# Normalised tiles 9 to 16 transposed by DMA, halo columns in a tile of their own

## The edit

Tiles 9 to 16 are no longer transposed on PE and copied from PSUM. SyncE issues eight DMA transposes of 128x128 bf16 for each of them, from `lnb` to `lnT`, on the queue that also loads `x`, and two semaphores (one for each `lnb` buffer) count them. ACT's normalisation of tile 11 and later waits for the DMA transposes of the tile two before; tiles 9 and 10 still wait for PE. The first use at `gs` 16, and the reuse of the `lnb` memory by `dt`, wait for all of them. The three halo columns move from the head of each row of `lnT` to a tile `halo`, so that a row of `lnT` is 2,048 columns (4,096 bytes) instead of 2,052, and every column offset into it is 4 lower.

```diff
-LW = 2052
+LW = 2048
+    sb("halo", [128, 32], BF16, R2 + 32768)
@@ sp
+                if i >= 14:
+                    sp_transpose(s, i - 5)
...
             for t in range(5):
                 sp_reload(s, t)
+                sp_transpose(s, 12 + t)
...
+        def sp_transpose(s, i):
+            s.wait_ge(S["lnb_act"], i + 1)
+            for k in range(8):
+                s.dma_start_transpose(out=lnT[:, k, 128 * (i - 1):128 * i],
+                                      in_=lnb[i % 2][:, 128 * k:128 * (k + 1)]).then_inc(TD[i % 2], 16)
@@ pe
-                if 9 <= 8 + gs <= 16:
-                    pe_ln_transpose(t, 8 + gs)
@@ mix_group
-                ins = t.matmul(PS[q % 4][:, 0:n], win[slot][:, 128 * k:128 * (k + 1)], lnT[:, k, c0:c0 + n],
+                ins = t.matmul(PS[q % 4][:, 0:n], win[slot][:, 128 * k:128 * (k + 1)],
+                               lnT[:, k, c0:c0 + n] if n == 512 else halo[:, k, 1:4],
@@ pe_xs, gs == 16
-                    t.wait_ge(S["tev_act"], 9)
-                    t.wait_ge(S["tev_ve"], 8)
+                    t.wait_ge(TD[0], 512)
+                    t.wait_ge(TD[1], 512)
@@ dve, in the loop over gs
-                if 9 <= 8 + gs <= 16 and (8 + gs) % 2 == 1:
-                    evac_ln(8 + gs)
@@ dve_dt
-            v.wait_ge(S["tr_pe"], 17)
+            v.wait_ge(TD[0], 512)
+            v.wait_ge(TD[1], 512)
@@ act, norm_x
-                if i >= 2:
+                if i >= 11:
+                    s.wait_ge(TD[i % 2], 128 * ((i - 9) // 2))
+                elif i >= 2:
                     s.wait_ge(S["tr_pe"], i - 1)
@@ act, in the loop over gs
-                if 9 <= 8 + gs <= 16 and (8 + gs) % 2 == 0:
-                    evac_ln(8 + gs)
```

More of the change, by code:

```diff
@@ L89 @@
     "mix_pe", "mix_act", "cv_tap", "cv_ve", "xc_act", "xp_pe", "pz_ve", "dt_ve",
-    "sp_pe", "ex_act", "sp_act", "ya_ve",
+    "td0", "td1", "sp_pe", "ex_act", "sp_act", "ya_ve",
     "op_pe", "bn1_ve", "rs2_pl", "t_ve", "bn2_ve", "rs3_pl", "ln2_act", "tp_pe", "lt_act",
@@ L209, in build @@
     lnT = T["lnT"][:].rearrange("p (k w) -> p k w", w=LW)
+    halo = T["halo"][:].rearrange("p (k w) -> p k w", w=4)
     yv = T["y"][:].rearrange("p (c w) -> p c w", w=TOK)
@@ L334, in build @@
         SL = [S[f"sl{i}"] for i in range(3)]
+        TD = [S["td0"], S["td1"]]
         SX = [S[f"sx{i}"] for i in range(5)]
@@ L676, in pe_start @@
             t.wait_ge(S["tev_ve"], 2)
-            mix_group(t, 0, 0, 0, 1, 3)
-            mix_group(t, 0, 1, 0, 4, 512)
+            mix_group(t, 0, 0, 0, -1, 3)
+            mix_group(t, 0, 1, 0, 0, 512)
             pe_ln_transpose(t, 6)
             t.wait_ge(WINS[1], 16)
-            mix_group(t, 0, 3, 1, 4, 512)
+            mix_group(t, 0, 3, 1, 0, 512)
             pe_ln_transpose(t, 7)
             t.wait_ge(WINS[2], 16)
-            mix_group(t, 1, 0, 2, 1, 3)
-            mix_group(t, 1, 1, 2, 4, 512)
+            mix_group(t, 1, 0, 2, -1, 3)
+            mix_group(t, 1, 1, 2, 0, 512)
             pe_ln_transpose(t, 8)
             t.wait_ge(WINS[3], 16)
-            mix_group(t, 1, 3, 3, 4, 512)
+            mix_group(t, 1, 3, 3, 0, 512)
             t.wait_ge(S["tev_act"], 5)
@@ L691, in pe_start @@
             for gs in range(2):
-                mix_group(t, gs, 2, 2 * gs, 516, 512)
-                mix_group(t, gs, 4, 2 * gs + 1, 516, 512)
+                mix_group(t, gs, 2, 2 * gs, 512, 512)
+                mix_group(t, gs, 4, 2 * gs + 1, 512, 512)
         def pe_xs(t, gs):
@@ L698, in pe_xs @@
             if gs < 16:
-                mix_group(t, gs, 0, r % 6, 1, 3)
-                mix_group(t, gs, 1, r % 6, 4, 512)
-                mix_group(t, gs, 2, r % 6, 516, 512)
+                mix_group(t, gs, 0, r % 6, -1, 3)
+                mix_group(t, gs, 1, r % 6, 0, 512)
+                mix_group(t, gs, 2, r % 6, 512, 512)
             else:
                 if gs == 16:
-                    t.wait_ge(S["tev_act"], 9)
-                    t.wait_ge(S["tev_ve"], 8)
-                mix_group(t, gs, 0, r % 6, 1028, 512)
-                mix_group(t, gs, 1, r % 6, 1540, 512)
+                    t.wait_ge(TD[0], 512)
+                    t.wait_ge(TD[1], 512)
+                mix_group(t, gs, 0, r % 6, 1024, 512)
+                mix_group(t, gs, 1, r % 6, 1536, 512)
         def pe_z(t, gs):
@@ L711, in pe_z @@
             t.wait_ge(WINS[r % 6], 16 * (r // 6 + 1))
-            j0, c0 = (3, 4) if gs < 16 else (2, 1028)
+            j0, c0 = (3, 0) if gs < 16 else (2, 1024)
             mix_group(t, gs, j0, r % 6, c0, 512)
@@ L748, in pe_outproj @@
                 k = 4 * half + j
-                ins = t.matmul(PS[bank][:, 128 * j:128 * (j + 1)], lnT[:, k, 4 + 128 * it:4 + 128 * (it + 1)],
+                ins = t.matmul(PS[bank][:, 128 * j:128 * (j + 1)], lnT[:, k, 128 * it:128 * (it + 1)],
                                T["id_bf"][:], start=False, stop=(j == 3), skip_group_check=True)
@@ L884, in evac_ln @@
                 v.wait_ge(S["tr_pe"], i + 1)
-                v.tensor_copy(lnT[:, :, 4 + 128 * (i - 1):4 + 128 * i],
+                v.tensor_copy(lnT[:, :, 128 * (i - 1):128 * i],
                               PB[7].rearrange("p (k j) -> p k j", j=128)).then_inc(S["tev_ve"], 1)
@@ L1291, in evac_ln @@
                 if i == 0:
-                    s.copy(lnT[:, :, 1:4], PB[6][:, 0:32].rearrange("p (k j) -> p k j", j=4)[:, :, 0:3]
+                    s.copy(halo[:, :, 1:4], PB[6][:, 0:32].rearrange("p (k j) -> p k j", j=4)[:, :, 0:3]
                            ).then_inc(S["tev_act"], 1)
                 else:
-                    s.copy(lnT[:, :, 4 + 128 * (i - 1):4 + 128 * i],
+                    s.copy(lnT[:, :, 128 * (i - 1):128 * i],
                            PB[6].rearrange("p (k j) -> p k j", j=128)).then_inc(S["tev_act"], 1)
```

## What the kernel has to compute

```python
x = x + _layernorm(_L0_attn_ref(_layernorm(x), W_in, conv_w, conv_b, W_x, W_dt, b_dt, W_out))
x = x + _layernorm(_L0_ffn_ref(_layernorm(x), W_router, W1, b1, Wo, bo, gamma, beta))

# _L0_attn_ref (D = 1024, d_inner = 2048, sequences of 8192 tokens)
xz = x @ W_in.T;  xs, z = halves of xz
xc = silu(causal_conv4(xs) + conv_b)
dt = (xc @ W_x.T)[..., :32]
out = (xc * softplus(dt @ W_dt.T + b_dt) * silu(z)) @ W_out.T + x
# _L0_ffn_ref: top-1 router over 4 experts, gelu(x @ W1[e] + b1[e]) @ Wo + bo + x, layer norm
```

## The kernel as it stood

| | |
|---|---|
| median time | 988.03 us |
| profiled execution: its own time | 989.34 us |
| profiled execution: span of the slowest core | 987.5 us |
| PE busy | 925.7 us (94%) |
| DVE busy | 631.3 us (64%) |
| ACT busy | 502.3 us (51%) |
| queue of SyncE (q1), share of 16 DMA engines | 11.2% |
| queue of POOL (q0), share of 16 DMA engines | 57.0% |

### One profiled run, no edit

The page is one execution under the profiler, slowest core; times in us unless marked ns, Lnnn a source line. Parts: engine busy times, 40 slices in busy tenths (PEclk is TensorE's granted clock), DMA queues, the critical chain, the costliest instruction groups (busy, mean ns, idle before and its releaser), DMA issues.

```text
span 987.5 us, 18622 instructions; the slowest of 8 cores (981.2 to 987.5 us)
## 1 busy us (share of the span) xinstructions
PE 925.7 (94%) x6447; PEld 547.1 (55%) x6447; DVE 631.3 (64%) x1641; ACT 502.3 (51%) x942; POOL 229.6 (23%) x385
## 2 busy tenths in 40 slices
PE   3999999999999999958999999999999999999992
PEld 3444444444434555527888888888885444444440
DVE  5798777787866888772366666666660320357964
ACT  4575445888746774223456555555552000168643
POOL 4332211111022222234111111111114102226530
PEclk8999999999999999968999999999999999999996
DMA  9966557656359656375266777777778959987751
GB/s 218 212 145 138 86 71 116 107 94 107 54 74 188 156 160 155 124 117 161 58 107 112 127 126 116 122 113 125 121 117 147 279 76 141 164 209 234 238 180 59
DMA packets 54100, 134.69 MB, mean 136 GB/s; under 512 B 7988, under 2 KB 16308, under 8 KB 54007
## 3 DMA queue, kind: packets, MB, share of 16 engines
q0 software_dynamic: 41568, 102.37, 57.0%
q1 hardware_dynamic: 12440, 31.14, 11.2%
HBM read 180.50 MB, written 20.99 MB: 204 GB/s over the span
## 4 chain that ended last, share of the span: by engine, by line
PE 70%; DVE 11%; DMA 7%; issue 5%; ACT 3%; POOL 2%; DVEq 0%; POOLq 0%; ACTq 0%
PE ps L847 23%; PE ps L665 22%; PE ps L615 10%; PE ps L745 7%; PE ps L832 4%; DMA x2g<-x_tok,idxc 3%; DMA y_out<-Y,idxc 2%; DVE st L872 1%; DMA x<-x_loc 1%; DVE st L873 1%; PE ps L817 1%; DMA win<-w_in_t 1%; PE ps L735 1%; DVE Y L1059 1%; PE ps L720 1%
## 5 line engine op out<-in xcount | busy, mean ns | idle before, releaser
L665 PE MATMUL ps<-lnT,win 128*128 128x512 bf16 (+1 forms) x1152 | 232.8, 357 | 4.7 <-ACT xs L1445 2.5
L1492 ACT ACTIVATE h<-ps,b1w 128x256 f32 (+1 forms) x352 | 157.3, 447 | 143.2 <-PE ps L847 93.1
L665 PEld LDWEIGHTS ps<-lnT,win 128*128 128x128 bf16 x1152 | 100.7, 98 | 125.9 <-issue 13.6
L847 PE MATMUL ps<-xsT,wc 128*128 128x256 bf16 (+1 forms) x1344 | 127.4, 255 | 0.0
L1107 DVE SCALAR_TENSOR_TENSOR acc<-xs,conv_w,acc 128x512 f32<-128x512 bf16 x180 | 121.8, 746 | 0.0
L847 PEld LDWEIGHTS ps<-xsT,wc 128*128 128x128 bf16 x1344 | 115.0, 98 | 10.8
L745 PE MATMUL ps<-wout,y 128*128 128x512 bf16 x512 | 117.6, 383 | 0.0
L1228 DVE COPY wc<-wq 128x512 bf16 x336 | 93.2, 298 | 36.3 <-PE ps L832 6.4
L1398 ACT ACTIVATE junk<-Y,fsc 128x1024 bf16<-128x1024 f32 x32 | 36.5, 1142 | 147.4 <-DVE fsc L1076 133.1
L615 PE MATMUL ps<-wq,h 128*128 128x512 bf16 x512 | 110.7, 379 | 0.0
L847 PE MATMUL ps<-xsT,wd 128*128 128x256 bf16 x672 | 98.0, 272 | 2.0 <-DVE wc L1228 0.3
(11 more groups left out here) (191 smaller groups left out, 1169.6 us busy)
## 6 DMA issues: line engine op xcount, KB each, us to landing
wq<-w_t POOLq DMA_DIRECT2D x56, 512.0 KB, 5.4
x<-x_loc SPq DMA_DIRECT2D x32, 512.0 KB, 6.4
win<-w_in_t POOLq DMA_DIRECT2D x64, 256.0 KB, 5.0
x_tok<-x SPq DMA_DIRECT2D x16, 512.5 KB, 9.7
wq<-wo_t POOLq DMA_DIRECT2D x16, 512.0 KB, 8.2
h<-wo_t POOLq DMA_DIRECT2D x7, 1024.0 KB, 19.8
wout<-w_out_t POOLq DMA_DIRECT2D x8, 512.0 KB, 7.2
ln_tok<-ln SPq DMA_DIRECT2D x16, 256.0 KB, 3.8
```

The costliest lines, as they stand in the source:

```text
L665: ins = t.matmul(PS[q % 4][:, 0:n], win[slot][:, 128 * k:128 * (k + 1)], lnT[:, k, c0:c0 + n], start=(k == 0), stop=(k == 7))
L847: ins = t.matmul(ps_slot(s), wc_place(g, s)[:, 128 * k:128 * (k + 1)], xs_slot(s)[:, 4 * kh + k, :], start=(kh == 0 and k == 0 and s < 7), ...
L1492: s.activation(h[:, bass.ds(v + hrow(m), width(w))], ps, AF.Gelu, bias=T["b1w"][:, 32 * w + m:32 * w + m + 1]).then_inc(S["g_act"], 1)
```

## On the chip

Run time went up by 2.4%.

The kernel after takes 1010.12 us (median of 5 runs) against 988.86 us before (5 runs): 21.3 us more, ratio 1.0242 with a 95% interval of 1.0178 to 1.0307. The ratio leaves out the slowest run after (1027.28 us), in which two cores were granted a lower clock (0.94, the others 0.96 to 0.97), but keeps one of 1021.70 us with two such cores (0.95), and so lies above that of the medians (1.0215).

A forecast was written before the change was run, and what follows sets the result against it. PE was taken as the limit where the change acts: 0.44 us freed in each of eight steps, 3.5 us in all, counted as 3.3, with everything else hidden or nothing, gave 984.7 us, range 982.5 to 1003.

The forecast's parts named there:

- PE is the limit, and what is taken out of it comes off the end: At 60 to 80 us PE is busy all 20 us at full clock, so PE time removed there shortens the kernel.
- 0.44 us in each of eight steps, 3.3 us in all: Steps losing their PE transpose go from 7.99 to 7.55 us; 3.5 us in all, counted as 3.3 for the first step.
- The eight transposes of a tile have 14.8 us, less 5.1 for a load of x, so over one microsecond each; I take it that they fit: On the DMA queue, 9.7 us remain for a tile's eight transposes before ACT's normalisation would wait; they stay hidden.
- About 1.5 us each, 12 us a tile, 24 us, 1008 us: Queue slower than the 8 us step; six normalisations (tiles 11 to 16) wait 4 us each, PE stops; slower, chance 0.32.
- The halo tile and the shorter rows: nothing: The new lnT layout changes no count of matmuls, so it was given no time.
- Weights are loaded steps ahead and absorb more DMA traffic: Weight loads, issued steps ahead, should absorb the added DMA traffic; no time was given for it.

## Review

### Why the prediction missed

The prediction was 984.7 us, a gain of 3.3; the chips gave 1010.12 us, a loss of 21.3.

**The main cause.** SyncE spends about 1.2 us in its instruction stream on each 128x128 DMA transpose (median 1,202 ns, 64 times), so with the load of x in between a tile takes 11 us, where PE, which works through one block of channels for each tile, allows 7.55. With two `lnb` buffers, ACT may be two tiles ahead of the queue and no more; it waited six times, 32.0 us in all on the profiled core, in the normalisation of tiles 11 to 16. ACT works in order and also empties PE's banks, so PE idled 18.2 us more, and ran 7.5 us longer on the same matmuls in the stretches where its granted clock was 0.77 to 0.91. With buffers of their own for tiles 11 to 16 and every transpose as it was, the kernel took 984.78 us against 987.69 before: the wait is the cause, shown. With one instruction for a whole tile and still two buffers it took 987.04 us.

**"PE is the limit, and what is taken out of it comes off the end": right.** In the kernel before PE was busy for 20 of 20 us from 60 to 80 us. With buffers of their own for tiles 11 to 16, so that ACT does not wait, the steps that had held a PE transpose fell from 7.99 to 7.55 us.

**"0.44 us in each of eight steps, 3.3 us in all": right in size.** With the waits gone the kernel gained 2.9 us by the medians (ratio 0.9969, 0.9959 to 0.9980).

**"The eight transposes of a tile have 14.8 us, less 5.1 for a load of x, so over one microsecond each; I take it that they fit": the step that failed.** It set the time of one tile against a window of two steps. That is the test of a latency. But both buffers are served by one queue, one after the other, so every 8 us a new tile comes due: the test of a rate is eight transposes and one load in 7.55 to 8 us, under 0.95 us for each transpose. The load of x in that budget counts not with its landing (5.1 us) but with its 0.57 us on SyncE: (7.55 - 0.57) / 8 = 0.87 us. Measured were 1.2 us in the median and 1.3 in the mean. By the wrong test the median would just have fitted (9.6 of 9.7 us); by the right one it does not. Sending only every second tile through the queue, so that the rate fits, took the loss away (986.65 us against 987.69, ratio 0.9995), with each transpose as slow as before.

**"About 1.5 us each, 12 us a tile, 24 us, 1008 us": the opposing case, given a chance of 0.32, is what happened.** Its mechanism was right: the queue is late, the normalisation waits for it, ACT works in order, and PE stops. Its terms were not: a tile took 11.2 us, not 12; the six waits of ACT came to 32.0 us, not 24; PE did not lose all of ACT's waiting but 18.2 us of idle time; and the lower clock, 7.5 us, was not in it. That 24 - 3.5 = 20.5 lies so near the measured 21.3 is in part luck, as these errors offset each other. The range ended at 1003 us, below this case's own 1008. The price of the transpose was unknown, and the chances should have leaned to this side: a budget that is used up "without much room" by an operation whose price no row shows is no budget.

**"The halo tile and the shorter rows: nothing": right.** Alone they gave 987.65 us against 987.69.

**"Weights are loaded steps ahead and absorb more DMA traffic": right.** PE's idle time before the product with W_in names ACT, not a weight load, for 22.8 of 22.9 us in the kernel after.

The Trainium skill (Advanced Engine Details and Errata, X-Bar Transpose (TRN2)) says that "TRN2 transpose DMAs are as fast as regular DMAs". By that rule, as an estimate, a tile of 256 KB would have fitted with ease, as a 512 KB load landed in 5.1 us before. The trace does not agree for blocks of this size: with one instruction for 256 KB of tile the landing took 11.1 us in the median, where the 512 KB loads of x beside it landed in 7.9, and on each of the other seven cores too the transposes landed later than these loads (7.8 to 10.0 us against 5.5 to 8.2). In the kernel with eight instructions a tile what set the pace was SyncE's 1.2 us per instruction. The measurement decides.

### What to carry to other kernels

When work moves to a queue, make two tests: does one piece arrive in time (latency, which buffers can hide), and does the queue deliver as often as the consumer asks (rate, which buffers hide only as long as there are enough of them; here six more, one for each late tile, were enough, and fewer were not tried). Count small DMAs by their number times the time of one in the issuing engine's stream, here 1.2 us. More data in one instruction and more buffers each took the loss away here (987.04 and 984.78 us). A wait put on an engine that works in order and also empties the banks of the busiest one is in part paid by the busiest one (here 18.2 us of idle time for 32.0 us of waiting): ask what stands behind the wait in the same stream.

### What the runs showed of the hardware

- A DMA transpose in SyncE's stream took 1,084 to 2,603 ns (median 1,202) for 128x128 bf16, and 1,222 to 7,178 ns (median 2,684) for 128x1024. A plain load of 512 KB, issued between 37 and 125 us, took 0.33 to 0.59 us there.
- A whole tile as one transpose landed in 6.7 to 15.1 us (median 11.1; 7.8 to 10.0 on the other seven cores); small ones landed in 3.8 us in the median in the kernel after and in 6.2 us with buffers of their own, with the same 1.2 us on SyncE.
- PE paused five times for ACT to empty the banks of z, 19.1 us in all. After the pauses of 5.0, 3.8 and 6.1 us the granted clock was 0.59 (54.7 to 60 us), 0.57 (76 to 80 us) and 0.50 (111 to 116 us), so mostly or all at the lower of its two levels, 1.2 GHz; after those of 1.6 and 2.7 us it was 1.00 (87 to 97 and 97 to 100 us). The kernel with buffers of its own had 1.00 from 45 to 120 us. The lower clock made the pauses dearer by 7.5 us over the stage.
